# Two-layer attention and expert block on one core: expert-weight roundings at other steps of the turn, and the softmax maximum from three products of 368 keys

**Trace summary.** The page is one execution under the profiler, slowest core; times in us unless marked ns, Lnnn a source line. Parts: engine busy times, 40 slices in busy tenths (PEclk is TensorE's granted clock), DMA queues, the critical chain, the costliest instruction groups (busy, mean ns, idle before and its releaser), DMA issues.

```text
span 2066.4 us, 46456 instructions
## 1 busy us (share of the span) xinstructions
PE 1770.2 (86%) x18226; PEld 1350.6 (65%) x18226; DVE 1289.7 (62%) x2595; ACT 702.4 (34%) x1295; POOL 898.8 (43%) x851
## 2 busy tenths in 40 slices
PE   2799889988998988998899873799999837999798
PEld 1577667766776666777677761577777624556587
DVE  8666776676766567676766674333377376336576
ACT  1333433333433443333343331344444311123122
POOL 4155645554553354556455552455455412112222
PEclk9889999998999999999999986899999956559599
DMA  7142424242422242424242409211111200000000
GB/s 189 32 103 61 113 54 113 61 113 60 107 61 56 61 113 54 113 61 113 54 113 62 108 32 372 63 56 51 59 58 40 61 26 0 1 1 2 31 11 31
DMA packets 67718, 148.44 MB, mean 72 GB/s; under 512 B 14779, under 2 KB 37619, under 8 KB 66996
## 3 DMA queue, kind: packets, MB, share of 16 engines
q1 hardware_dynamic: 63764, 135.20, 24.6%
q0 software_dynamic: 3744, 10.26, 1.3%
HBM read 57.85 MB, written 35.21 MB: 45 GB/s over the span
## 4 chain that ended last, share of the span: by engine, by line
PE 75%; DVE 13%; issue 4%; ACT 2%; DMA 2%; POOL 1%; SPq 1%; ACTq 0%; POOLq 0%; DVEq 0%
PE ps L1737 26%; PE ps L1835 12%; PE ps L1772 7%; PE ps L1815 7%; PE ps L2002 6%; PE ps L1816 6%; PE ps L2092 5%; PE ps L1770 2%; DMA QA<-Q_h 2%; DVE Y L418 1%; DVE AT L1224 1%; DVE latf L1286 1%; DVE wtmp L1277 1%; ACT PT L939 1%; DVE PR L1249 1%
## 5 line engine op out<-in xcount | busy, mean ns | idle before, releaser
L727 POOL TENSOR_TENSOR PR<-PT 128x512 f16<-128x512 f32 (+1 forms) x416 | 436.9, 1059 | 514.9 <-ACT PT L939 514.5
L939 ACT ACTIVATE PT<-ps 128x512 f32<-128x512 f32 (+1 forms) x576 | 328.8, 597 | 415.8 <-PE ps L1816 415.2
L1177 DVE TENSOR_REDUCE mxs<-ps 128x1 f32<-128x512 f32 x512 | 343.4, 688 | 116.8 <-PE ps L1772 106.3
L1835 PE MATMUL ps<-V_h,PT 128*128 128x65 f16 (+1 forms) x2304 | 345.7, 202 | 5.4 <-POOL PR L727 4.3
L1835 PE MATMUL ps<-V_l,PT 128*128 128x65 f16 (+1 forms) x2304 | 340.1, 200 | 0.0
L1835 PE MATMUL ps<-V_l,PR 128*128 128x65 f16 (+1 forms) x2304 | 338.2, 199 | 0.0
L1835 PE MATMUL ps<-V_h,PR 128*128 128x65 f16 (+1 forms) x2304 | 337.8, 199 | 0.0
L1815 PE MATMUL ps<-QA,KA 128*128 128x512 f32 (+1 forms) x576 | 262.9, 456 | 79.1 <-ACT PT L939 74.2
L1835 PEld LDWEIGHTS ps<-V_h,PT 128*128 128x128 bf16 (+1 forms) x2304 | 234.8, 102 | 119.1 <-issue 87.6
L1816 PE MATMUL ps<-QB,KB 65*128 65x512 f32 (+1 forms) x576 | 245.7, 427 | 0.0
L1835 PEld LDWEIGHTS ps<-V_l,PT 128*128 128x128 bf16 (+1 forms) x2304 | 236.7, 103 | 0.4
(11 more groups left out here) (356 smaller groups left out, 3812.6 us busy)
## 6 DMA issues: line engine op xcount, KB each, us to landing
QA<-Q_h SPq DMA_DIRECT2D x64, 256.0 KB, 4.7
latf<-wexp SPq DMA_DIRECT2D x32, 512.0 KB, 6.0
wsplit<-wst SPq DMA_DIRECT2D x32, 512.0 KB, 5.0
wx<-wsplit SPq DMA_DIRECT2D x8, 2048.0 KB
KA<-K_h SPq DMA_DIRECT2D x32, 275.5 KB, 3.1
KA<-K_l SPq DMA_DIRECT2D x32, 275.5 KB, 3.9
KB<-K_h SPq DMA_DIRECT2D x32, 275.5 KB, 5.5
QB<-Q_l SPq DMA_DIRECT2D x32, 256.0 KB, 6.2
```

The lines of the kernel that those rows point to most:

```text
L727: nc.gpsimd.tensor_tensor(PR[0:m, s % RING, :], PT[0:m, s % RING, :], upper(s)[0:m], ALU.subtract).then_inc(s_rem_pool, 1)
L939: nc.scalar.activation(PT[0:m, s % RING, :], score_banks[s % 2][0:m], ACT.Exp, scale=HD ** -0.5).then_inc(s_exp, 1)
L1177: r = nc.vector.reduce_max(mxs[:, a, t:t + 1], max_banks[:, a * HALF:a * HALF + HALF], AX.X)
L1835: mm = nc.tensor.matmul(pv_bank[:, q, :], p, v, start=(kt == 0 and q == 0 and k == 0), stop=(kt == KT - 1 and k == 3), skip_group_check=True)
```

**Starting point.**

- time of the runs: 2072.67 us median (2069.05 to 2073.54, 3 runs)
- the profiled execution: 2068.15 us, span of its instructions 2066.4 us
- TensorE busy: 1770.2 us (86%)
- VectorE busy: 1289.7 us (62%)
- GpSimd busy: 898.8 us (43%)
- ScalarE busy: 702.4 us (34%)
- mean granted TensorE clock: 0.89 of full speed
- chain that ended last, by engine: PE 75%, DVE 13%, issue 4%, ACT 2%, DMA 2%

**Reference program.**

```python
x = x + L0_xattn(ctx, layernorm(x))      # queries AND extra keys from the 1024 tokens, 16 heads of 64
x = x + L0_ffn(layernorm(x))             # 8 experts 256-1024-256, top 2, each a relu MLP, layernorm
x = x + L1_xattn(layernorm(x), ctx, ctx) # 16 heads of 16, 77 keys, causal mask
x = x + L1_ffn(layernorm(x))             # 4 gated experts, identity experts, depthwise convolution
```

**Change tried.** Three things are edited.

1. ACT rounds piece 2g before the exponentials of steps 22 and 23 (it was 18 and 19), and piece 2g+1 before those of steps 0 and 1 of the next turn (it was 33 and 34 of the same turn). POOL's low parts go to steps 25 and 26 (20 and 21) and to steps 3 and 4 of the next turn (34 and 35). The last piece, which has no next turn, is rounded at step 35 of the last turn.
2. DVE scales piece 2g+1 at its step 30 (it was 31).
3. A tile's maximum comes from three products of 368 keys (columns 0, 368 and 734 on, so that two columns are taken twice) in banks 2, 3 and 4. Part 0 is the first product, part 1 the other two; DVE reduces bank 2 alone and banks 3 and 4 with one instruction (L1186 and L1188 of the changed kernel). The reduction of four results of 78 keys is gone, and `mxs` has two columns a tile where it had three.

```diff
--- before.py
+++ after.py
@@ -141,7 +141,7 @@
         vs = sb0("vs", [P, 4])
         PVS = sb0("PVS", [P, 2, 4, HD + 1])
         rsum = sb0("rsum", [P, 4])
-        mxs = sb0("mxs", [P, 3, TB])
+        mxs = sb0("mxs", [P, 2, TB])
         maxs = sb0("maxs", [P, TB])
         maxT = [sb0(f"maxT{h}", [TB, P], F32R) for h in range(2)]
         st0.close()
@@ -520,9 +520,21 @@
         QK_AT, M0_AT, M0_MAX, M0_T = 10, 20, 28, 29
         WQK_AT, WO_SPLIT_AT = 7, 16
 
-        WMAX_AT, WSCALE_AT = {13: 0, 29: 1}, {15: 0, 31: 1}
-        WHI_AT = {18: (0, 0), 19: (0, 1), 33: (1, 0), 34: (1, 1)}
-        WLO_AT = {20: (0, 0), 21: (0, 1), 34: (1, 0), 35: (1, 1)}
+        WMAX_AT, WSCALE_AT = {13: 0, 29: 1}, {15: 0, 30: 1}
+        WHI_AT, WLO_AT = {22: 0, 23: 1}, {25: 0, 26: 1}
+        WHI_NEXT, WLO_NEXT = {0: 0, 1: 1}, {3: 0, 4: 1}
+
+        def piece_halves(at, at_next, g, s):
+
+            jobs = [(2 * g, at[s])] if s in at else []
+            if s in at_next and g > 0:
+                jobs.append((2 * g - 1, at_next[s]))
+            if s == STEPS - 1 and g == B * PAIRS - 1:
+                jobs += [(2 * g + 1, 0), (2 * g + 1, 1)]
+            return jobs
+
+        MAXW = NKP // 3
+        MAXC, MAX_PARTS = (0, MAXW, NK - MAXW), ((0,), (1, 2))
         PIECE = [divmod(k, PIECES) for k in range(E0 * PIECES)]
 
         SLOT0, OG_AT = SLOTS, {28: 0, 33: 1}
@@ -733,9 +745,8 @@
                     if s == WO_SPLIT_AT:
                         pool.wait_ge(s_job, jobs_before(b, i) + AWJOBS)
                         split(wo_raw, wo, s_wo_raw, g + b + 1, s_wo)
-                    if s in WLO_AT:
-                        i2, a = WLO_AT[s]
-                        k, cols = 2 * g + i2, slice(HALF * a, HALF * a + HALF)
+                    for k, a in piece_halves(WLO_AT, WLO_NEXT, g, s):
+                        cols = slice(HALF * a, HALF * a + HALF)
                         pool.wait_ge(s_wsh, 2 * k + a + 1)
                         nc.gpsimd.tensor_tensor(wst[:, 1, cols], latf[:, a, :], wst[:, 0, cols], ALU.subtract).then_inc(s_wsl, 1)
 
@@ -927,9 +938,8 @@
                     m = P if s % KT < TB else S
                     if g == 0 and s == 0:
                         act.wait_ge(s_pref, 16 * 2 * B)
-                    if s in WHI_AT:
-                        i2, a = WHI_AT[s]
-                        k, cols = 2 * g + i2, slice(HALF * a, HALF * a + HALF)
+                    for k, a in piece_halves(WHI_AT, WHI_NEXT, g, s):
+                        cols = slice(HALF * a, HALF * a + HALF)
                         act.wait_ge(s_wscale, k + 1)
                         if k >= 1:
                             act.wait_ge(s_wst, 16 * k)
@@ -1172,15 +1182,10 @@
             nc.vector.tensor_scalar(vs[:, 1:2], vs[:, 3:4], 1.0 / 16384.0, None, ALU.mult)
 
             def max_tile(t, n):
-                for a in range(2):
-                    dve.wait_ge(s_mx, 2 * n + a + 1)
-                    r = nc.vector.reduce_max(mxs[:, a, t:t + 1], max_banks[:, a * HALF:a * HALF + HALF], AX.X)
-                    if a == 0:
-                        r.then_inc(s_mxfree, 1)
-                if t % 4 == 3:
-                    r = nc.vector.reduce_max(mxs[:, 2, t - 3:t + 1],
-                                             small_bank[:, 0:4 * SP].rearrange("p (t s) -> p t s", t=4), AX.X)
-                r.then_inc(s_mxfree, 1)
+                dve.wait_ge(s_mx, 2 * n + 1)
+                nc.vector.tensor_reduce(mxs[:, 0, t:t + 1], ps[:, 2, 0:MAXW], AX.X, ALU.max).then_inc(s_mxfree, 1)
+                dve.wait_ge(s_mx, 2 * n + 2)
+                nc.vector.tensor_reduce(mxs[:, 1, t:t + 1], ps[:, 3:5, 0:MAXW], AX.XY, ALU.max).then_inc(s_mxfree, 1)
 
             def max_join(n):
                 dve.wait_ge(s_mxfree, 2 * n + 2)
@@ -1766,11 +1771,9 @@
 
                 pe.wait_ge(s_mxfree, 2 * n + a + 1)
                 q = QA[h][:, t * P:t * P + P]
-                if a == 1:
-                    nc.tensor.matmul(small_bank[:, t % 4 * SP:t % 4 * SP + SP], q, KA[h][:, T:NK],
-                                     start=True, stop=True)
-                nc.tensor.matmul(max_banks[:, a * HALF:a * HALF + HALF], q, KA[h][:, a * HALF:a * HALF + HALF],
-                                 start=True, stop=True).then_inc(s_mx, 1)
+                for i in MAX_PARTS[a]:
+                    mm = nc.tensor.matmul(ps[:, 2 + i, 0:MAXW], q, KA[h][:, MAXC[i]:MAXC[i] + MAXW], start=True, stop=True)
+                mm.then_inc(s_mx, 1)
 
             def max_tile(h, t, n):
                 for a in range(2):
```

**After the run.** New time over old: 0.9588, so faster.

| | before | changed |
|---|---|---|
| median of the runs | 2070.86 us (2067.3 to 2073.54, 4 runs) | 1983.07 us (1979.7 to 1995.59, 4 runs) |
| the profiled execution | 2068.15 us, span 2066.4 | 1986.3 us, span 1984.5 |
| mean granted TensorE clock | 0.89 | 0.906 |

The ratio is 0.9588 (95% interval 0.9541 to 0.9635): 88 us less, where 49 were forecast. The sign was right, and the time lies 9 us outside the range.

What follows compares the result with a forecast made beforehand. TensorE was taken to bound the stage of the 16 turns, with its idle time and slow clock to be won. Terms of -52, +5 and -2 made -49 us, from the 2072.67 us median to 2024; range 1992 to 2057.

Steps and rivals of the forecast that it cites:

- Term A: End of a turn: 2.69 us TensorE idle time and the half clock behind it go, less two 0.5 us costs; -52 us.
- Term B: Middle of a turn, steps 16 to 20 and the clock after: -15 us for late turns, +20 for slow clock; +5 us.
- Steps 16 to 20 are fenced by a DMA: Middle of a turn: TensorE takes up step 20's product 7.95 us after the DMA's issue, so earlier idle time gives nothing.
- No part of the change touches either end: Middle of a turn: the change moves neither the DMA's issue nor TensorE's taking up of its product, 7.95 us apart.
- The other half: Step 20: the clock falls behind 2.74 us of idle time, slowing maxima of steps 20 to 27 in two turns of three; +20 us.
- Term C: The tile maximum: savings on TensorE and VectorE against a 0.15 us wait a pair, 0.25 saved once a turn; -2 us.
- more is won: Rival: the clock stays up at turn's end and middle, and the load is in time; 1988 us, chance 0.15.
- rival of the slow clock: The clock falls at step 20 in all 15 turns and often at the turn's end; some 2056 us, chance 0.22.
- rival of the late load: Turn's end: the piece's load lands late and delays VectorE's queued remainder and TensorE; slower, 2098 us at 6 us late, chance 0.06.
- The signs I had named: Profile signs: no scaling waits or 2.69 us idle, about 9 us to transposes, step 20 idle 2 us or more, pairs no shorter.

**Why the prediction was wrong.**

**Term A (-52).** The mechanism was right: the roundings waited for the scaling and held exponentials and scores, and the half clock came behind the idle time. Steps 30 to 36 lost 4.09 us a turn instead of 3.5; with 5.0, 3.3 and 3.6 in the first, eighth and last turns (1.5 each had been put down for the last two, and none apart for the first) that makes -65. Of the two costs that were charged, one did not come. The late load: I had 0.5 us, because SP would take 1.4 us each for store and load and the load 6.0 to land. The low parts were done about when I had them, but SP took 0.33 and 0.43 and the load 4.3, so that it landed some 3 us ahead of its use. I had read the issue cost from a place where both DMAs stood right behind six others; here they cost a quarter of that. The other cost came, and somewhat larger: exponential 0 was late, and TensorE stands 0.69 us for it where I had 0.5. That leaves 4.09 - 2.69 + 0.69 = 2.1 us a turn for the clock, where I had 1.8.

**Term B (+5).** This is the step that failed most, and at both of its halves. "Steps 16 to 20 are fenced by a DMA" was true of the turn that I showed and of four others. In the other ten turns TensorE, slowed by the half clock behind its 1.93 us, came to step 20 later than the copies did, so that all of the idle time and the slow products counted until the copies' landing became the new limit. I had taken two thirds of that, half of the 15 turns at 2 us: -15. The price was right (20.5 us in ten turns are 2.05 each), the number of turns was not; the waits of the kernel before, 5 times for `QA<-Q_h`, would have given it. "No part of the change touches either end" was wrong too, by less: the five turns that had waited gained 0.6 us each because the copies landed earlier. With 1.0 in the last turn, steps 15 to 20 made -24.6. What moved the landing is open.

The other half, +20 for a clock that falls at step 20, was the right event at twice its size. It fell in 10 of 15 turns, as I had put it ("two turns of three"), and filling the wait shows what it cost: 0.64 us a turn as a mean of all turns, 0.93 a fall, some +9 in all. I took the price, 2 us a fall, from a turn's end. In steps 20 to 28 of the changed kernel TensorE also waits for VectorE's long reductions, which run at their own pace, so that a slower TensorE costs less; in the two kernels whose reductions hold it less a fall cost 1.33 and 1.38. That these waits are the reason is argued from these three kernels; no run changed the waits alone. B came to about -15.

**Term C (-2).** The wait for the long reduction came where I had put it, at twice its size: 0.35 us a pair (530.04) where I had 0.15, so that in steps 20 to 28 a pair got 0.66 / 4 = 0.16 us longer where I had 0.03. What I missed on the other side is larger. I gave 0.25 once a turn for the dropped reduction; putting it back cost 0.38 in steps 3 to 11 and 0.88 in steps 28 to 30, since the normalisation and the join stand right behind it on VectorE, TensorE's transpose waits for these, and the normalisation now starts ahead of POOL's remainder. C came to -7.

**The sum** is about -65 - 15 - 7 = -87, against the 87.8 less that the turns took. All three terms missed to the same side. The step that weighs most is B (20 us), then A (13), then C (5). The rival "more is won" (1988 us, chance 0.15) had nearly these three numbers, -65, -15 and -5. That is a coincidence in B: it had the clock staying up at both places and -15 for it, where the runs had -24.6 and +9 for a clock that fell at step 20. The rival of the slow clock had the fall at step 20, but in all turns instead of two thirds, also at the turn's end, where it never came in an ordinary turn, and at a price twice too high. The rival of the late load had the right queue and a margin of 0.3 us that was in truth some 3.

**The signs I had named** came as put: the waits of roundings for the scaling all but gone (13.6 us of 99.9), the 2.69 and the 0.50 behind it gone, 8.0 us to the transposes where I had 9, an idle time over 2 us at step 20, pairs no shorter. None of them separated -49 from -88.

**What to carry to other kernels.**

Price an instruction at the end of a chain by what stands behind it on its engine and who waits there, not by its duration: 473 ns were worth 0.88 us. Before a wait in one turn is taken for the limit of all turns, count it over the run: here the copies were waited for in 5 turns of 15. Read a DMA's issue cost and a low clock's cost at the place where they will stand: the issue cost a quarter of what was read elsewhere, and a fall of the clock 0.93 or 1.33 us, depending on whether the slowed engine waits for another one anyway. Where TensorE must wait and its clock falls behind the wait, work that nobody needs can be cheaper than standing still, and a balance between engines may show its worth only once the clock stays up.

**What was unexpected of the hardware.**

- The granted clock was 0.50 behind 2.18 us of idle time at step 20 (it fell in 10 of 15 turns), and also behind 1.67 us with `attend` moved in front of them (9 of 15); with nine products of 512 columns in the gap it stayed at 1.00 there in all turns. The Trainium skill ("TensorE: Matmul & The Clock Gate", HAM oscillation) describes a clock that falls where blocks of products wait for a DMA, and advises an order that doesn't wait. The runs agree, behind waits that are shorter than those it describes, and show a second remedy.
- The issue of a DMA took 0.33 and 0.43 us on an SP queue that had been idle for some us, and 1.33 and 1.46 us for the same two right behind six others. The same load landed 4.3 us behind its issue in the one kernel and 6.0 in the other (medians of 32).
- When a normalisation of VectorE and a remainder of POOL overlapped at a turn's end, the one that had started first took its usual time (1.04 us for POOL, 0.48 for VectorE) and the other was slowed (to 1.26 and 1.29 us), in all 15 turns of either kernel; a lead of 0.06 to 0.09 us decided it.
- The copies between SBUF tiles mostly landed either some 7.15 or some 7.8 us behind their issue. In the first eight turns the late landing went with ScalarE's roundings at their old place (steps 18 and 19), in the later turns mostly not; with the roundings moved it came in one turn of the changed kernel and in five of the kernel with the wait filled. No run here tells why.
